# Making ternary weight codes with one pass on VectorE and a sign on ScalarE

**Profiler page.** How to read it: one execution, slowest core, us unless ns; L and a number is a source line. 1 busy time by engine, 2 the same in 40 slices (tenths; PEclk the granted TensorE clock), 3 DMA queues, 4 the chain that set the end, 5 groups by cost and what they waited for, 6 DMA issues and landing times.

```text
span 2911.5 us, 79731 instructions; the slowest of 8 cores (2898.4 to 2911.5 us)
## 1 busy us (share of the span) xinstructions
PE 2615.3 (90%) x30918; PEld 1534.1 (53%) x30918; DVE 1773.0 (61%) x3057; ACT 1413.1 (49%) x1893; POOL 762.7 (26%) x726
## 2 busy tenths in 40 slices
PE   5888888888888888886549999999999999999998
PEld 4666666666566566564324444444444444444444
DVE  2577778777778778877735455455455455455453
ACT  4667766776666677565214333333333333333332
POOL 3445554555456455554200000000000000000000
PEclk9999999999999999998669999999999999999999
DMA  9333334434434334433520000000000000000000
GB/s 187 99 118 125 96 122 133 126 116 125 135 104 132 126 120 118 135 97 119 193 101 15 23 23 30 23 23 30 23 22 30 22 23 30 23 22 30 22 23 22
DMA packets 108732, 224.43 MB, mean 77 GB/s; under 512 B 48976, under 2 KB 61392, under 8 KB 107728
## 3 DMA queue, kind: packets, MB, share of 16 engines
q1 hardware_dynamic: 104480, 203.53, 21.1%
q0 software_dynamic: 3888, 15.80, 3.2%
HBM read 180.54 MB, written 46.14 MB: 78 GB/s over the span
## 4 chain that ended last, share of the span: by engine, by line
PE 75%; DVE 7%; issue 6%; SPq 6%; DMA 3%; POOL 1%; ACT 1%; DVEq 1%; ACTq 0%; POOLq 0%
PE Fp L1053 15%; PE Fp L1073 15%; PE Fp L1060 15%; PE Gp L720 5%; SPq L476 5%; PE Gp L863 4%; PE Fp L897 4%; PE Gp L750 3%; PE Gp L737 3%; PE Gp L792 2%; PE Fp L904 2%; PE Gp L1041 2%; DMA hnfm<-hn 2%; DVE x1t L1255 1%; DMA wblk<-w 1%
## 5 line engine op out<-in xcount | busy, mean ns | idle before, releaser
L1053 PE MATMUL Fp<-wg,xqfm 128*128 128x512 fp8e4 x2048 | 485.5, 380 | 1.3 <-ACT xqfm L1623 1.3
L1060 PE MATMUL Fp<-wu,xqfm 128*128 128x512 fp8e4 x2048 | 484.8, 380 | 0.0
L1638 ACT ACTIVATE sil<-Fp,xsc 128x512 f32<-128x512 f32 x256 | 175.8, 687 | 562.1 <-PE Fp L1053 562.1
L1073 PE MATMUL Fp<-wd,hqfm 128*128 128x512 fp8e4 x2048 | 447.2, 379 | 0.0
L1372 DVE SCALAR_TENSOR_TENSOR h<-Fp,xsc,sil 128x512 f32<-128x512 f32 x256 | 192.1, 750 | 371.6 <-PE Fp L1060 368.8
L701 POOL TENSOR_TENSOR lnv<-lnv,mhalf 128x1 f32<-128x1 f32 x32 | 17.6, 549 | 1404.0 <-DVE lnv L1412 1404.0
L1060 PEld LDWEIGHTS Fp<-wu,xqfm 128*128 128x128 bf16 x2048 | 200.7, 98 | 242.7 <-issue 1.9
L1073 PEld LDWEIGHTS Fp<-wd,hqfm 128*128 128x128 bf16 x2048 | 200.3, 98 | 241.4
L1053 PEld LDWEIGHTS Fp<-wg,xqfm 128*128 128x128 bf16 x2048 | 194.1, 98 | 207.3 <-issue 3.2
L720 PE MATMUL Gp<-xfm,wqkvT 128*128 128x256 bf16 x2048 | 252.6, 278 | 38.8 <-ACT qkvs L1481 25.0
L720 PEld LDWEIGHTS Gp<-xfm,wqkvT 128*128 128x128 bf16 x2048 | 194.4, 99 | 70.1 <-issue 41.3
(11 more groups left out here) (178 smaller groups left out, 4309.5 us busy)
## 6 DMA issues: line engine op xcount, KB each, us to landing
wblk<-w SPq DMA_DIRECT2D x192, 512.0 KB, 5.4
x1t<-x SPq DMA_DIRECT2D x32, 512.0 KB, 4.8
x1s<-x1t SPq DMA_DIRECT2D x32, 512.0 KB, 2.9
x1g<-x1s SPq DMA_DIRECT2D x32, 512.0 KB, 3.3
out<-ot SPq DMA_DIRECT2D x32, 512.0 KB, 2.6
w8s<-w8o SPq DMA_DIRECT2D x96, 128.0 KB, 4.2
xfm<-xT POOLq DMA_DIRECT2D x15, 512.0 KB, 6.8
hnfm<-hn SPq DMA_TRANSPOSE x256, 2.8
```

The costliest lines, as they stand in the source:

```text
L1053: r = e.matmul(psg, lhsT=xqfm[:, xb + ic * 128: xb + (ic + 1) * 128], rhs=wg8[:, ic * INNER + cc * 512: ic * INNER + (cc + 1) * 512], star ...
L1060: r = e.matmul(psu, lhsT=xqfm[:, xb + ic * 128: xb + (ic + 1) * 128], rhs=wu8[:, ic * INNER + cc * 512: ic * INNER + (cc + 1) * 512], star ...
L1073: r = e.matmul(psolA if oc == 0 else psolB, lhsT=hqfm[:, kk * 128:(kk + 1) * 128], rhs=wd8[:, kk * 1024 + oc * 512: kk * 1024 + (oc + 1) * ...
L1638: e.activation(out=sil[:, (cc % 2) * 512:(cc % 2) * 512 + 512], in_=psg, func=AF.Silu, scale=xsc[:, 4 + 2 * (t % 2):5 + 2 * (t % 2)]).then ...
```

**Timings so far.**

- time, median of 3 runs: 2933.65 us (2920.53 to 2966.88)
- span of the profiled execution, slowest core: 2911.5 us (cores 2898.4 to 2911.5); it has no time of its own beside its span
- TensorE busy: 2615.3 us, 90%
- VectorE busy: 1773.0 us, 61%
- ScalarE busy: 1413.1 us, 49%
- GpSimd busy: 762.7 us, 26%
- mean granted TensorE clock: 0.963 to 0.967 of full speed
- phase 1: about the first 1500 us; tern blocks from about 420 us on

**Reference program.**

```python
def _forward(x, ...):                       # per batch element, 4096 tokens x 1024
    mixed = silu(causal_conv4(x @ W_qkv.T)); q, k, v = split(mixed)   # 8 key heads, 16 value heads
    z = x @ W_z.T; beta = sigmoid(x @ W_b.T); g = -exp(A_log) * softplus(x @ W_a.T + dt_bias)
    def step(S, inp):                         # gated delta rule, one step for each token
        S = S * exp(g_t)
        delta = (v_t - S.k_t) * beta_t
        S = S + k_t (x) delta
        return S, S.q_t
    h = rms_norm(o * silu(z)) * norm_weight
    return h @ W_out.T

def _weight_quant(w):                         # <- what the change touches
    scale = 1.0 / clip(mean(abs(w)), 1e-5)
    return clip(round(w * scale), -1.0, 1.0) / scale

def _act_quant(x):
    scale = 127.0 / clip(max(abs(x), -1), 1e-5)
    return clip(round(x * scale), -128, 127) / scale

def _bitlinear(x, w): return _act_quant(x) @ _weight_quant(w).T

x = layernorm(x + attn(x))
x = layernorm(x + _bitlinear(silu(_bitlinear(x, w_gate)) * _bitlinear(x, w_up), w_down))
```

**Modification.** VectorE now does the first pass: it multiplies the block by the scale and adds 1.5*2^23, in place, at lag 0. ScalarE does the second at lag 1: it takes the sign of the block less 1.5*2^23 and writes the fp8 code, which is the rounded value cut to -1, 0 or 1. The third pass and its two buffers are gone. The block's buffer comes free when ScalarE's pass is done; the codes are stored at lag 2 instead of 3. The abs passes stay on ScalarE at lag 0.

```diff
--- before.py
+++ after.py
@@ -129,7 +129,6 @@
     s_wrs = sem("abs_rowsum")
     s_wsc = sem("w_scale")
     s_wrd = sem("w_rounded")
-    s_wmn = sem("w_capped")
     s_w8 = sem("w_codes")
     s_w8s = [sem("codes_stored%d" % i) for i in range(3)]
     s_w8l = [sem("gate_codes"), sem("up_codes"), sem("down_codes")]
@@ -159,6 +158,7 @@
     identB = sbt("identB", [128, 128], BF16)
     srep = sbt("srep", [128, 8], F32)
     mgc = sbt("mgc", [128, 1], F32)
+    ngc = sbt("ngc", [128, 1], F32)
     mhalf = sbt("mhalf", [128, 1], F32)
 
 
@@ -242,7 +242,6 @@
     ones = sA("ones", [128, 128], F32)
     sgs = sA("sgs", [128, 100], F32)
     wblk = [sA("wblk%d" % i, [128, 1024], F32) for i in range(5)]
-    wcap = [sA("wcap%d" % i, [128, 1024], BF16) for i in range(2)]
     w8o = [sA("w8o%d" % i, [128, 1024], F8) for i in range(3)]
     esA.close()
 
@@ -419,7 +418,7 @@
         if kind == "abs":
             e.wait_ge(s_wab, n + 1)
         else:
-            e.wait_ge(s_wmn, n + 1)
+            e.wait_ge(s_w8, n + 1)
 
     def sync_load(e, k):
         if not 0 <= k < len(WLIST):
@@ -435,7 +434,7 @@
             return
         for j in range(0 if k == 0 else k + 3, k + 4):
             sync_load(e, j)
-        for _, n in blocks(t, i, 3, ("tern",)):
+        for _, n in blocks(t, i, 2, ("tern",)):
             m, r = divmod(n, 32)
             e.wait_ge(s_w8, n + 1)
             e.dma_start(out=w8_d[m, :, r * 1024:(r + 1) * 1024], in_=w8o[n % 3][:]).then_inc(s_w8s[n % 3], 16)
@@ -529,6 +528,7 @@
         e.memset(negh[:], -0.5)
         e.memset(mhalf[:], -0.5)
         e.memset(mgc[:], MAGIC)
+        e.memset(ngc[:], -MAGIC)
         e.memset(ones[:], 1.0)
         e.memset(Sf[:], 0.0)
         e.drain()
@@ -1122,18 +1122,12 @@
             e.tensor_scalar(out=w, in0=w, scalar1=nwcol[:, 0:1], scalar2=None, op0=ALU.mult).then_inc(s_wov, 1)
 
     def v_cap(e, t, i):
-        for k, n in blocks(t, i, 2, ("tern",)):
-            e.wait_ge(s_wmn, n + 1)
-            if n >= 3:
-                e.wait_ge(s_w8s[n % 3], 16 * (n // 3))
-            e.tensor_scalar(out=w8o[n % 3][:], in0=wcap[n % 2][:], scalar1=-1.0, scalar2=None, op0=ALU.max,
-                            saturate=False).then_inc(s_w8, 1)
-        for k, n in blocks(t, i, 1, ("tern",)):
-            e.wait_ge(s_wrd, n + 1)
-            if n >= 2:
-                e.wait_ge(s_w8, n - 1)
-            e.tensor_scalar(out=wcap[n % 2][:], in0=wblk[k % 5][:], scalar1=-MAGIC, scalar2=1.0, op0=ALU.add,
-                            op1=ALU.min).then_inc(s_wmn, 1)
+        for k, n in blocks(t, i, 0, ("tern",)):
+            m = n // 32
+            e.wait_ge(s_wl[k % 5], 16 * (k // 5 + 1))
+            e.wait_ge(s_wsc, m + 1)
+            e.tensor_scalar(out=wblk[k % 5][:], in0=wblk[k % 5][:], scalar1=srep[:, 4 + m:5 + m], scalar2=MAGIC,
+                            op0=ALU.mult, op1=ALU.add).then_inc(s_wrd, 1)
 
     def v_rowsum(e, t):
         for m in tot_at(t):
@@ -1443,16 +1437,16 @@
         e.activation(out=negexpA[:], in_=negexpA[:], func=AF.Exp).then_inc(s_nega, 1)
 
     def a_w(e, t, i):
-        for k, n in blocks(t, i, 0, ("abs", "tern")):
+        for k, n in blocks(t, i, 0, ("abs",)):
             e.wait_ge(s_wl[k % 5], 16 * (k // 5 + 1))
             w = wblk[k % 5]
-            if WLIST[k][0] == "abs":
-                e.activation(out=w[:], in_=w[:], func=AF.Abs, accum_out=sgs[:, n:n + 1]).then_inc(s_wab, 1)
-            else:
-                m = n // 32
-                e.wait_ge(s_wsc, m + 1)
-                e.activation(out=w[:], in_=w[:], func=AF.Identity, scale=srep[:, 4 + m:5 + m],
-                             bias=mgc[:, 0:1]).then_inc(s_wrd, 1)
+            e.activation(out=w[:], in_=w[:], func=AF.Abs, accum_out=sgs[:, n:n + 1]).then_inc(s_wab, 1)
+        for k, n in blocks(t, i, 1, ("tern",)):
+            e.wait_ge(s_wrd, n + 1)
+            if n >= 3:
+                e.wait_ge(s_w8s[n % 3], 16 * (n // 3))
+            e.activation(out=w8o[n % 3][:], in_=wblk[k % 5][:], func=AF.Sign, bias=ngc[:, 0:1],
+                             saturate=False).then_inc(s_w8, 1)
 
     def a_round(e, t, k, w):
         if not has_tile(t):
```

**Outcome.** Change in run time: +1.5%.

| | before | after |
|---|---|---|
| time, median | 2927.09 us | 2967.36 us |
| ratio | | 1.0151, 95% interval 1.0117 to 1.0185 |
| profiled execution: its time / its span | - / 2911.5 us | 2971.23 / 2969.7 us |
| VectorE busy | 1773.0 us | 1719.1 us |
| ScalarE busy | 1413.1 us | 1396.2 us |

Each of the two medians has one run in it from the chip's slower state, and the ratio goes by the fast runs alone.

The account below looks back on a forecast made before the run. In phase 1's code-making slots, TensorE about 88% busy with many short waits, the passes' places were taken to count more than their number; 20 us gained and about 18 lost gave 2931 us, range 2900 to 2972.

Parts of the forecast that it names:

- the price of the wait: Code-making slots of phase 1: ScalarE, waiting for VectorE's pass one place earlier, loses 0.5 to 1 us a slot, 13 to 26 us.
- the end of the slot: ScalarE waits there for VectorE's pass; the small copy freeing the bank for TensorE's next unit comes about 2 us later.
- the copy of P: A ScalarE copy in the code-making slots, forecast to come about 1 us later.
- one round's copy: ScalarE's copy for one round in the code-making slots, forecast to come about 1 us later.
- the saved pass: One VectorE pass of 0.68 us for each of 96 blocks, 65 us busy, mostly in VectorE's waits; perhaps 12 us gained.
- the earlier store: Codes stored at lag 2 leave the chain ahead of the transposes: up to 1 us every second slot, some 8 us gained.
- the pass ahead of the sum that opens the next tile's rounds: The removed VectorE pass on the path, just ahead of the 1.22 us sum: 0.6 us a slot, perhaps 12 us gained.
- The last eight slots: End of phase 1: ScalarE stands at a block behind the fifth round; counted within the 0.5 to 1 us a slot lost.
- The strongest rival to the forecast: ScalarE's waits reach TensorE in full, or signs need table loads: near 3000 us; slower by over 2% had chance 0.13.
- A table load at each sign: On ScalarE, the sign needs a 1.3 us table load each time beside the exponential's and silu's; ends near 3000 us.
- the waits reach TensorE in full: ScalarE's waits in the code-making slots cost TensorE 2.5 us a slot or more; ends near 3000 us.

**Why the prediction was wrong.**

The forecast was 2931 us, in the range 2900 to 2972 us, with no change to speak of; the kernel came out at 2967.36 us and 1.5% slower (ratio 1.0151, 1.0117 to 1.0185). The mechanism of the loss was in the forecast; its size was not. Differences between kernels are those of their ratios to the kernel before, times 2924 us.

**Main cause.** ScalarE works through a fixed order, and the change put into that order, ahead of copies that free TensorE's banks, a wait for VectorE's pass of the same block and the sign pass behind it. In the trace of the changed kernel ScalarE is idle 242 us over the span for that wait. With only ScalarE's order altered, the three sign passes of a slot standing behind the copies instead of ahead of them, the kernel takes 2899.4 us, 64 us less than the change as made. With the same passes, and the sign taken one place later (with a sixth block buffer and the store back at its old place), ScalarE hardly waits (3.2 us from 500 to 1100 us instead of 103.9) and the kernel takes 2891.76 us, 72 us less. Wait and pass share the loss: the wait alone, put back on that kernel of 2891.76 us, costs 36 us, and the same kind of wait put into the kernel before, where no sign pass follows it, costs 27 us.

**The step that failed: the price of the wait.** I put the ScalarE delays at 0.5 to 1 us a slot (a slot is one tile's share of phase 1), about 18 us in all; they cost 64 to 72. I had read the end of the slot rightly: the small copy that ran at 971.4 us, and that frees the bank for TensorE's next unit, would have to wait for a VectorE pass that ended at 973.5, about 2 us later. But I then averaged it against slots without such a copy. Every second slot, the even ones, has it, and three things came there. The first is the wait that I had counted. The second is the sign itself, 1.15 us, which stands between the end of the wait and the copy and which I had left out at this place: the copy started 3.46 us after TensorE had filled the bank, instead of 0.1 us, and TensorE's next unit started 2.7 us later than before, behind a gap of 2.56 us. The third is TensorE's clock: it was at the level of 1.2 GHz from 0.2 us after the start of that gap until some 4 us after its end, and the 16 matmuls of one unit took 2.70 us instead of 1.92, which together with the units ahead of it is another 1.5 us. From 420 to 1300 us the mean granted clock was 0.94 against 0.98. The even slots in which passes for the scale and for the codes alternate grew by 4.0 us each, from 42.50 to 46.50, and the odd ones by 1.6 us.

**Which place.** The forecast named three: the end of the slot, the copy of P, and one round's copy. Moving the sign of the last place alone behind the copies gave 2922.43 us (ratio 1.0000, 0.9979 to 1.0021), about 44 us less than the change as made; moving the other two as well gave another 20 us. So the end of the slot cost most; the other two were not told apart.

**The gain.** I gave the saved pass and the earlier store 20 us. With the wait gone or moved out of the way, the two-pass scheme is 28 us faster than the kernel before (sign one place later) or 20 us (signs moved in order). The first has the store at its old place, so those 28 us owe nothing to the earlier store, which I had given 8; a sixth buffer is in them. Here the sign of the step was right, and its size too small by up to 8 us. In the kernel as changed, the part that I had put on the pass ahead of the sum that opens the next tile's rounds could not come in full: VectorE stood idle ahead of that sum for TensorE's matmuls, 37.6 us in 16 waits, against 3.8 us in 2 before.

**The last eight slots.** I forecast a loss where all blocks are made into codes. There was none: 44.08 us a slot before and 44.10 after. With the sign one place later these slots take 42.26 us. That the pass saved and the wait's cost balanced out here fits these numbers, of one execution each, but was not tried by itself.

**The other way.** The strongest rival to the forecast had two halves. A table load at each sign did not happen: the trace has 98 table loads before and 98 after, with 96 sign passes added. That the waits reach TensorE in full, at 2.5 us a slot, was close to what came in the 17 slots that alternate (2.7 us on average); as the last eight lost nothing, the time stayed well below the 3000 us named for it.

**Not the cause.** The passes' own durations: 0.77 us for the new VectorE pass and 1.15 us for the sign, near what was forecast, and both are in the kernels that are 28 and 20 us faster than before. The sign standing right behind a pass of absolute values: with both at one place, other places than in the changed kernel, and no wait, the kernel takes 2885.95 us, as fast as with them apart; and at the end of the even slot of the changed kernel the pass ahead had ended 4.7 us before the wait did. Left open: how the second 36 us, between the wait alone and the change as made, divides among the sign behind the wait, one buffer less and the store's place. The sign made TensorE's gap 2.56 us long instead of 1.53, and the granted clock was as low with either. With the buffers and the store as in the change and only the signs moved, the kernel came within 8 us of the one with a sixth buffer, the old store and the sign one place later, which leaves buffer and store little, unless they cost only together with the wait.

**What to carry to other kernels.**

Where an engine serves others in a fixed order, a new dependency is priced by what stands behind it in that order: look up when the awaited pass ends, add the pass that runs after the wait, and compare that with the time at which the next copy ran before. The saved pass, on an engine that was busy 79% of the time from 420 to 1300 us, was worth about a third to a half of its busy time here (20 to 28 us for the 54 us by which VectorE's busy time fell), and a badly placed wait with the pass behind it cost more than all of it (64 to 72 us). One more buffer and one place more of lag, or the same pass moved behind the urgent copies, made the same change 28 or 20 us faster than the kernel before.

**What the runs showed of the hardware.**

A gap of 2.56 us on TensorE stood beside a lower clock: it fell to the level of 1.2 GHz 0.2 us into the gap (0.92 in the first 0.2 us, 0.50 in the next), the mean was 0.52 in the 4 us around the gap and 0.63 in the next 4, and the work right after took 1.01, 1.06 and 2.70 us for the units that took 0.61, 0.69 and 1.92 us before. With the wait alone and no sign pass behind it, the gap was 1.53 us, and the clock was again 0.52 and 0.63 in two stretches of 4 us. So here a gap shorter by 1 us did not spare the clock, and what sets off the fall is not shown by these traces. Over 420 to 1300 us the mean duration of the z matmuls (L750) was 422 ns after against 397 before.

Sign ran on ScalarE between a pass of abs and one of silu with no table load of its own: 98 loads in the trace before and 98 in the one after, none of them at the lines of sign, abs or identity. The Trainium skill, ScalarE: Activation LUTs, section Table sets: the hidden batching unit, has cheap functions such as abs and identity in every set as filler; the trace agrees, as far as those lines have no load, and shows the sign behaving in the same way.

VectorE's in-place pass on f32 with a scale read from a column took 0.77 us in the mean for 128 x 1024 (median 0.75, longest 2.39), 0.08 us more than the pass from f32 to bf16 with constants, and the sign into fp8 1.15 us where the scaled identity in place into f32 took 1.23 us.
